# A two-pixel lookup table laid out by rows in place of columns, built from even and odd columns

## The edit

- An entry now holds a pixel and the one below it, and entries go along the rows; two entries in a row are again the four corners. The index becomes y * 256 + x, and the order of the four weights follows.
- Each pixel is multiplied once: one product takes the even columns of a row of pixels, one the odd ones. The normalization is folded into the weights (`wkvs`) and the bias, so ScalarE's pass over x falls away. VectorE evicts a bank of 512 columns in one instruction in place of two, into the second half of the entry ("a pixel as the one below"); ScalarE copies it into the first half of the entry one row up. The row between the image halves is stored by itself.
- T holds 4 rows of pixels in each of two slots. A store still moves 256 KB, in DRAM in pieces of two entries (512 bytes).
- In the plan the table takes 1.05 groups per step in place of 1.25 (16 steps), and pooling starts at group 77.6 in place of 80.1 and takes .36 in place of .31 groups per step (64 steps).
- The statistics' four handshake semaphores become one counter (left out below).

```diff
-HEAD_ENTRIES = H * W
+HEAD_ENTRIES = (H - 1) * W
...
-                    dve.tensor_tensor(wts[:, :, :, h, 2 * yr + xs].rearrange("p n s -> p s n"), by_half(wt[:, 1, yr, :]), by_half(wt[:, 0, xs, :]), ALU.mult)
+                    dve.tensor_tensor(wts[:, :, :, h, 2 * xs + yr].rearrange("p n s -> p s n"), by_half(wt[:, 1, yr, :]), by_half(wt[:, 0, xs, :]), ALU.mult)
...
-            st.done(dve.tensor_scalar(tmp[3][:, :], cell[:, 0, :], float(H), None, ALU.mult))
-            st.done(dve.tensor_tensor(tmp[4][:, :], tmp[3][:, :], cell[:, 1, :], ALU.add))
+            st.done(dve.tensor_scalar(tmp[3][:, :], cell[:, 1, :], float(W), None, ALU.mult))
+            st.done(dve.tensor_tensor(tmp[4][:, :], tmp[3][:, :], cell[:, 0, :], ALU.add))
...
 def stage_table(nc, name, home, ctx, sems, rate, x, ring, c, aff, aff_ready, table):
     m = Buffers(nc, name, ctx, home, sems)
+    TR = 4
+    SUB = HALF // TR
     xt = m.sb("x", [P, 2, CH])
-    xn = m.sb("xn", [P, 2, CH + 8])
-    T = m.sb("T", [P, 2, 2, HEADS, ROWS, 2, 2 * HD])
-    pad_ready = m.sem("pad_ready")
+    wkvs = m.sb("wkvs", [P, 2 * P])
+    shift = m.sb("shift", [P, P])
+    bias = m.sb("bias", [P, 2 * P])
+    T = m.sb("T", [P, 2, 2 * HEADS, TR, 2, 2, 2 * HD])
+    edge = m.sb("edge", [P, HEADS, 2, 2, 2 * HD])
     x_loaded = [m.sem(f"x_loaded{i}") for i in range(2)]
-    xn_ready = m.sem("xn_ready")
+    weights_ready = m.sem("weights_ready")
+    bias_summed = m.sem("bias_summed")
+    bias_ready = m.sem("bias_ready")
     ps_ready = m.sem("ps_ready")
     ps_free = m.sem("ps_free")
+    copied = m.sem("copied")
+    edge_copied = m.sem("edge_copied")
     t_stored = [m.sem(f"t_stored{i}") for i in range(2)]
-    table_v = [[t.rearrange("(x y) e -> x y e", x=W) for t in slot] for slot in table]
-    BANKS = 2 * ROWS
+    edge_stored = m.sem("edge_stored")
+    table_v = [[t.rearrange("(y m a) e -> m y (a e)", a=2, m=P) for t in slot] for slot in table]
+    at = lambda q, j: (TR * q + j) / ROWS
+    STORE = 16 * 2 * HEADS
     def sync(sp, pos, after):
         yield -1.2
         begin(sp, after)
+
+        def store(q):
+            first = 1 if q == 0 else 0
+            sp.wait_ge(copied, 2 * q + 1)
+            sp.wait_ge(ps_free, TR * (q + 1))
+            for s in range(2):
+                y = s * HALF + TR * q - 1 + first
+                for h in range(HEADS):
+                    sp.dma_start(table_v[pos["slot"]][h][:, y:y + TR - first, :],
+                                 T[:, q % 2, s * HEADS + h, first:, :, :, :].rearrange("p i a s c -> p i (a s c)")).then_inc(t_stored[q % 2], 16)
+
         for k in range(NCH + 1):
             if k < NCH:
                 yield k - 1.2
                 if k > 1:
-                    sp.wait_ge(xn_ready, k - 1)
+                    sp.wait_ge(ps_ready, (k - 1) * ROWS)
                 for s in range(2):
                     sp.dma_start(xt[s * C:(s + 1) * C, k % 2, :], half_rows(x, pos["image"], s, k * ROWS, ROWS)).then_inc(x_loaded[k % 2], 16)
-            for xh in range(2):
-                if k:
-                    yield k - 1 + (.6, 1.1)[xh]
-                    sp.wait_ge(ps_free, (k - 1) * BANKS + (xh + 1) * ROWS)
-                    for s in range(2):
-                        for h in range(HEADS):
-                            sp.dma_start(table_v[pos["slot"]][h][xh * P:(xh + 1) * P, (k - 1) * ROWS + s * HALF:k * ROWS + s * HALF, :],
-                                         T[:, xh, s, h, :, :, :].rearrange("p y x c -> p y (x c)")).then_inc(t_stored[xh], 16)
+            if k:
+                for q in (2 * k - 2, 2 * k - 1):
+                    yield at(q, TR + 1.5)
+                    store(q)
+        yield NCH + .4
+        sp.wait_ge(edge_copied, 2)
+        for h in range(HEADS):
+            sp.dma_start(table_v[pos["slot"]][h][:, HALF - 1, :], edge[:, h, :, :, :].rearrange("p a s c -> p (a s c)")).then_inc(edge_stored, 16)
         yield NCH + 1
-        for xh in range(2):
-            sp.wait_ge(t_stored[xh], NCH * 16 * 2 * HEADS)
+        for b in range(2):
+            sp.wait_ge(t_stored[b], SUB // 2 * STORE)
+        sp.wait_ge(edge_stored, 16 * HEADS)
     def scalar(act, pos, after):
+        for q in range(SUB):
+            b = q % 2
+            yield at(q, 4.2)
+            act.wait_ge(ps_free, TR * q + 3)
+            if q == 0:
+                act.activation(edge[:, :, :, 1, :], T[:, 0, HEADS:, 0, :, 1, :], ACT.Copy).then_inc(edge_copied, 1)
+            act.activation(T[:, b, :, 1:TR, :, 0, :].rearrange("p n i a c -> p n (i a) c"), T[:, b, :, 0:TR - 1, :, 1, :].rearrange("p n i a c -> p n (i a) c"),
+                           ACT.Copy).then_inc(copied, 1)
+            yield at(q, 5.2)
+            act.wait_ge(ps_free, TR * (q + 1))
+            if q == SUB - 1:
+                act.activation(edge[:, :, :, 0, :], T[:, b, 0:HEADS, TR - 1, :, 1, :], ACT.Copy).then_inc(edge_copied, 1)
+            else:
+                if q:
+                    act.wait_ge(t_stored[1 - b], (q + 1) // 2 * STORE)
+                act.activation(T[:, 1 - b, :, 0, :, 0, :], T[:, b, :, TR - 1, :, 1, :], ACT.Copy).then_inc(copied, 1)
+
+    def tensor(pe, pos, after):
         yield -.4
-        act.wait_ge(*aff_ready)
-        act.wait_ge(pad_ready, 1)
+        pe.wait_ge(weights_ready, 1)
+        pe.matmul(ring[:, 2, 0:P], shift[0:C, :], c["wkv"][0:C, 0, :], start=True, stop=True).then_inc(bias_summed, 1)
         for k in range(NCH):
-            yield k - .4
-            act.wait_ge(x_loaded[k % 2], (k // 2 + 1) * 32)
-            if k > 1:
-                act.wait_ge(ps_ready, (k - 1) * BANKS)
-            act.activation(xn[:, k % 2, 0:CH], xt[:, k % 2, :], ACT.Identity, bias=aff[:, 1:2], scale=aff[:, 0:1]).then_inc(xn_ready, 1)
-
-    def tensor(pe, pos, after):
-        for k in range(NCH):
-            for i in range(BANKS):
-                n, xh, r = k * BANKS + i, i // ROWS, i % ROWS
-                yield k + i / BANKS
-                if i == 0:
-                    pe.wait_ge(xn_ready, k + 1)
+            for r in range(ROWS):
+                n = k * ROWS + r
+                yield k + r / ROWS
+                if r == 0:
+                    pe.wait_ge(x_loaded[k % 2], (k // 2 + 1) * 32)
+                if n == 2:
+                    pe.wait_ge(bias_ready, 1)
                 if n >= RING:
                     pe.wait_ge(ps_free, n - RING + 1)
-                for sh in range(2):
-                    o = r * W + xh * P + sh
-                    mm = pe.matmul(ring[:, n % RING, sh * 2 * P:(sh + 1) * 2 * P], xn[:, k % 2, o:o + P],
-                                   c["wkv"][:, :, :].rearrange("p s c -> p (s c)"), start=True, stop=True)
+                for a in range(2):
+                    mm = pe.matmul(ring[:, n % RING, a * 2 * P:(a + 1) * 2 * P], xt[:, k % 2, r * W:(r + 1) * W].rearrange("p (m a) -> p m a", a=2)[:, :, a],
+                                   wkvs[:, :], start=True, stop=True)
                 mm.then_inc(ps_ready, 1)
     def vector(dve, pos, after):
         yield -.6
         begin(dve, after)
-        dve.memset(xn[:, :, CH:CH + 8], 0.0).then_inc(pad_ready, 1)
+        dve.wait_ge(*aff_ready)
+        dve.tensor_scalar(wkvs[:, :], c["wkv"][:, :, :].rearrange("p s c -> p (s c)"), aff[:, 0:1], None, ALU.mult)
+        dve.tensor_scalar(shift[:, :], c["ones"][:, :], aff[:, 1:2], None, ALU.mult).then_inc(weights_ready, 1)
+        yield -.2
+        dve.wait_ge(bias_summed, 1)
+        for s in range(2):
+            last = dve.tensor_tensor(bias[:, s * P:(s + 1) * P], ring[:, 2, 0:P], c["bkv"][:, :], ALU.add)
+        last.then_inc(bias_ready, 1)
+        dve.wait_ge(bias_ready, 1)
+        over = bias[:, :].rearrange("p (a n c) -> p a n c", a=1, c=2 * HD).broadcast_to([P, 2, 2 * HEADS, 2 * HD])
         for k in range(NCH):
-            for i in range(BANKS):
-                n, xh, r = k * BANKS + i, i // ROWS, i % ROWS
-                yield k + (i + 1.3) / BANKS
-                if r == 0 and k:
-                    dve.wait_ge(t_stored[xh], k * (16 * 2 * HEADS))
+            for r in range(ROWS):
+                n = k * ROWS + r
+                q, j = n // TR, n % TR
+                yield k + (r + 1.3) / ROWS
+                if j == 0 and q > 1:
+                    dve.wait_ge(t_stored[q % 2], q // 2 * STORE)
+                    dve.wait_ge(copied, 2 * (q - 1))
                 dve.wait_ge(ps_ready, n + 1)
-                for s in range(2):
-                    last = dve.tensor_tensor(
-                        T[:, xh, s, :, r, :, :].rearrange("p h x c -> p x h c"),
-                        ring[:, n % RING, :].rearrange("p (x s h c) -> p s x h c", x=2, s=2, h=HEADS)[:, s],
-                        c["bkv"][:, :].rearrange("p (a h c) -> p a h c", a=1, h=HEADS).broadcast_to([P, 2, HEADS, 2 * HD]),
-                        ALU.add)
-                last.then_inc(ps_free, 1)
```

(31 more changed lines are left out.)

## The computation

```python
qkv = einsum('bchw,oc->bohw', groupnorm(x), qkv_w) + qkv_b     # 4 heads of 16 channels
def g(yi, xi): return img[:, yi, xi] * valid(yi, xi)
k_sel = (g(y0, x0) * (wy0 * wx0) + g(y0, x1) * (wy0 * wx1)
       + g(y1, x0) * (wy1 * wx0) + g(y1, x1) * (wy1 * wx1))    # v_sel the same
```

## Baseline

| | us |
|---|---|
| median of 3 runs | 24102.25 |
| lowest, highest | 24084.38, 24194.98 |
| span of the profiled execution | 24065.0 |
| TensorE (PE) busy in it | 18870.9 (78%) |
| VectorE (DVE) busy | 15711.4 (65%) |
| ScalarE (ACT) busy | 11124.5 (46%) |
| GpSimd (POOL) busy | 16034.7 (67%) |

### Profiler output for the unedited kernel

One profiled execution on the slowest core, in us unless ns is written; L12 is line 12 of the kernel. 1 busy time (PEld: TensorE's weight loads), 2 busy tenths in 40 slices (PEclk: granted clock), 3 DMA queues, 4 the chain that ended last, 5 costly groups with the idle time before them and its releaser, 6 DMA issues. The chain is left out here.

```text
span 24065.0 us, 327089 instructions
## 1 busy us (share of the span) xinstructions
PE 18870.9 (78%) x113280; PEld 15515.5 (64%) x113280; DVE 15711.4 (65%) x28819; ACT 11124.5 (46%) x28782; POOL 16034.7 (67%) x16420
## 2 busy tenths in 40 slices
PE   5567567898778977798778987789777897768878
PEld 3456446787567765776657875677656776557756
DVE  7656567755777567765777657775677655565563
ACT  1334545444454544544444454544445444454542
POOL 1777777766777667766677676776677766777700
PEclk8778778999889988899889998899888998888999
DMA  7346354666647764576646676477655765445767
GB/s 210 76 114 187 112 143 120 207 200 202 156 128 229 214 174 128 172 228 198 181 126 193 210 213 157 124 214 207 191 137 145 232 196 161 121 113 161 209 187 229
DMA packets 2223736, 4153.52 MB, mean 173 GB/s; under 512 B 552816, under 2 KB 1471856, under 8 KB 2086896
## 3 DMA queue, kind: packets, MB, share of 16 engines
q1 hardware_dynamic: 1689776, 3055.54, 42.5%
q0 software_dynamic: 524288, 1074.79, 17.5%
q10 hardware_dynamic: 8000, 2.06, 0.1%
HBM read 2707.29 MB, written 1423.44 MB: 172 GB/s over the span
## 5 line engine op out<-in xcount | busy, mean ns | idle before, releaser
L1252 POOL DMA_INDIRECT at_G<-table,at_idxg x16384 | 15936.1, 973 | 6681.0 <-issue 4836.4
L1308 ACT ACTIVATE at_E<-at_S,at_mx 128x64 f32<-128x64 f32 x16384 | 4053.2, 334 | 1340.5 <-DVE at_mx L1423 1327.2
L1370 PE MATMUL kc_attention<-kc_ident,at_M 128*128 128x128 f32 x16384 | 2841.2, 345 | 1688.3 <-DVE at_M L1431 1687.8
L1458 DVE SCALAR_TENSOR_TENSOR at_x<-kc_attention,kc_pb,at_x 128x256 f32<-128x256 f32 x1024 | 495.1, 484 | 5270.7 <-PE kc_attention L1393 5045.1
L1370 PEld LDWEIGHTS kc_attention<-kc_ident,at_M 128*128 128x128 f32 x16384 | 2661.9, 254 | 1857.2 <-DVE at_M L1431 1735.0
L1362 PE MATMUL kc_attention<-at_vals,at_PT 128*128 128x68 f32 x16384 | 2307.7, 300 | 822.5 <-DVE at_S L1415 471.3
L1431 DVE TENSOR_TENSOR at_M<-at_G,kc_attention 128x2048 f32<-128x2048 f32 x1024 | 2333.9, 2279 | 874.6 <-DMA at_G<-table,at_idxg 801.2
L1314 ACT ACTIVATE at_KM<-kc_attention,kc_headmask 128x256 f32<-128x256 f32 x4096 | 1600.7, 473 | 2779.9 <-PE kc_attention L1370 2774.5
L1362 PEld LDWEIGHTS kc_attention<-at_vals,at_PT 128*128 128x128 f32 x16384 | 2227.5, 217 | 993.2 <-issue 491.0
L1385 PE MATMUL kc_attention<-at_KM,at_Qm 128*128 128x256 f32 x8192 | 2257.4, 425 | 297.8 <-ACT at_KM L1314 296.5
L1280 ACT ACTIVATE at_Qm<-kc_attention,at_qb 64x256 f32<-64x256 f32 x2048 | 958.6, 468 | 3307.3 <-PE kc_attention L1335 3294.2
(11 more groups left out here) (232 smaller groups left out, 28263.1 us busy)
## 6 DMA issues: line engine op xcount, KB each, us to landing
table<-tb_T SPq DMA_DIRECT2D x2048, 256.0 KB, 3.1
pl_mt<-pool_matrices SPq DMA_DIRECT2D x512, 596.0 KB
at_G<-table,at_idxg POOLq DMA_INDIRECT x16384
cv_xr<-x_padded SPq DMA_DIRECT2D x256, 640.0 KB
st_x<-in_x SPq DMA_DIRECT2D x256, 512.0 KB, 8.8
tb_x<-in_x SPq DMA_DIRECT2D x256, 512.0 KB, 6.2
at_x<-in_x SPq DMA_DIRECT2D x256, 512.0 KB
x_padded<-at_x SPq DMA_DIRECT2D x256, 512.0 KB, 5.7
```

The costliest lines, as they stand in the source:

```text
L1252: pool.indirect_dma_start(self.G[n % 2][:, i, :, :].rearrange("p a c -> p (a c)"), None, entries, bass.IndirectOffsetOnAxis(ap=self.idxg[n ...
L1308: last = act.activation(self.E[:, p, h, p2, :], self.S[:, p, h, p2, :], ACT.Exp, bias=self.mx[:, i:i + 1])
L1370: mm = pe.matmul(self.kt_ps[:, p * P:(p + 1) * P], self.M[:, corner, 0, p * 2 * HEADS:(p + 1) * 2 * HEADS, :].rearrange("p n d -> p (n d)" ...
```

## Expected

Gathers set the pace; TensorE bound pooling and mostly the table, then DMA the new table. Pooling's 20 us less the table's 11 is 9 us in seven passes, plus 20 to 40 in the first table: about 90, so 24010 us, range 23600 to 24420.

## Timing with the edit

The kernel now needs 1.5% less time.

The change took the kernel from 24106.92 to 23729.86 us (medians of four runs each); the ratio is 0.9851 with a 95% interval of 0.9828 to 0.9873. The spans of the two profiled executions, 24065.0 and 23736.2 us, differ by 329 us.

A forecast was written before the change was run, and what follows sets the result against it.

The forecast's parts named there:

- one term of the forecast, the table's: Groups in which a pass's table is made: 441 us against 430 before, so 11 us a pass go back.
- Gathers set the pace, and a stretch gains only as far as it had stalled them: Undisturbed, GpSimd's gathers take 20.6 us a group; groups take 21.5 us during the table and 23.1 in pooling.
- Pooling: Pooling groups, bound by TensorE: 524 us become 23 x 21.9 = 504, a gain of 20 us in each of seven passes.
- The first table, made alone: At the start of the run, the first table gains some 20 to 40 us.
- The table mostly so [bound by TensorE]: While the table is made, TensorE is mostly the bound, busy for 389 of 440 us; halved products save 128 us an image.
- DMA becomes the limit: about 375 us: New table stage, 16.8 groups: transfers need 340 to 405 us, VectorE and ScalarE wait for stores, about 375 us.
- The rival that the forecast named: Table stage: 512-byte stores cost what gathered rows cost, 430 us, ending at 24350 us; slower by over 0.5% had 0.28.

## Looking back

### Why the range held, and why the gain was four times the one forecast

The forecast was 24010 us, a gain of about 90, with a range from 23600 to 24420; measured were 23729.86 us, a ratio of 0.9851. The range held because it was wide: it left room for one term of the forecast, the table's, that came out with the wrong sign. The main cause is two separate savings of about equal rank. Pooling spread over 23 of a pass's 128 groups in place of 20 is worth 0.0078 of the time (put back alone: 0.9929), and VectorE's halved eviction of the table 0.0058 (each bank evicted twice: 0.9909). With both put back the ratio is 0.9996, so together they carry the gain.

**Gathers set the pace, and a stretch gains only as far as it had stalled them: right.** GpSimd's waits for VectorE's product of the gathered samples fell from 1503.0 to 1149.9 us over the run, 353 us. That is about the 329 us between the two profiled spans.

**Pooling: right in mechanism, and near in size.** The forecast was 20 us in each of seven passes, because the same work of TensorE is spread over more groups. The 21 groups from 80 to 101 went from 488.2 to 465.5 us, 23 us. With only the plan of pooling put back they took 490.8 us, and the kernel 23950.3 us. That TensorE is what holds these groups was not tested by itself; the waits fit it, for VectorE waited 206 of 487 us for TensorE there before (159.0 and 46.9 in its two longest waits).

**The first table, made alone: right.** It was to gain 20 to 40 us; the first pass's groups began to finish 28 us earlier.

**"The table mostly so [bound by TensorE]": wrong, and this is one of the two steps that failed.** TensorE was the busiest engine in the groups in which the table is made (57 to 80), 441 of 499 us, and the forecast took that for the bound. With the products doubled again TensorE was busy for 451 us, yet these groups took 487.1 us a pass, 6 more than after the change, and the kernel 23806.43 us. With the evictions doubled, and products left halved, they took 498.2 us and the kernel 23882.66, where 498.8 us were before. VectorE was busy for only 363 of the 499 us, less than TensorE. But its program runs in order: evictions stand in it ahead of the product that frees the tiles for the next gathers. An additional VectorE instruction of the same size that holds no PSUM bank brought 492.0 us a pass and 23874.1 us, so most of that cost is VectorE's own time. These costs are each taken from the new kernel and need not add: 17 us for evictions and 6 for products, less 12 for shorter pieces, make 11 of the 18 us that a pass gained here; no run shows where the rest comes from. The Trainium skill says in "Perfetto Trace Analysis", Identifying the Most-Contended Engine, that the share of time with matmuls is a poor measure of how near TensorE is to its limit. These runs agree as far as they go: 67 us more of matmul time in the stretch (451 in place of 384) cost 6 us a pass.

**"DMA becomes the limit: about 375 us", so that the table gives back 11 us a pass: wrong in size, and in sign for the stretch.** The forecast gave the new stage 375 us for 16.8 groups, because its transfers need 340 to 405. The price of the pieces was within the bounds. A packet takes 104.8% x 275 us x 16 engines / 131930 = 35 ns in the first table after the change, loads of 8 KB included (mean size 81.60 MB / 131930 = 619 bytes), and 98.7% x 245 x 16 / 37554 = 103 ns with 2 KB pieces (2210 bytes): 17.7 and 21.5 bytes per ns, where 15 to 20 were assumed. The table's own pieces, sorted out of the trace by size, took 27.7 ns for 512 bytes and 86.4 ns for 2 KB. But the sum of the packets' times was taken for the stage's time, as if shares ended below 1. Packets of one engine overlap: in a pass's table, 357 us from the first to the last eviction, the share was 1.03, so 368 us of packet time passed in 357. VectorE and ScalarE did wait for stores, 94 us in the stretch of groups 57 to 80, yet the gathers were hardly held up: GpSimd's wait for VectorE was 13 us there, 32 before. The forecast comes to 375 + 6.2 x 20.6 = 503 us for the 23 groups from 57 to 80, and they took 481.1; for before it comes to 430 + 3 x 20.6 = 492, and they had taken 498.8. The Trainium skill warns in the same section of "Perfetto Trace Analysis" that the occupancy of the DMA engines misleads. The share of 104.8% here bears that out. The fear had a core: with the table's rows placed in DRAM so that each piece is 2 KB the kernel took 23652.27 us, so the short pieces (or their places in DRAM) cost about 0.4%, 12 us a pass.

**The rival that the forecast named** (the stage at 430 us and 24350 us in all, because the short pieces cost what gathered rows cost) did not come. By the forecast's own terms it would be 24395 us, 55 us more in each of seven passes. A 512-byte piece took 27.7 ns, against 33 for a gathered row before (19.8% x 400 us x 16 / (19.55 MB / 512 bytes)), packets overlapped, and the stage took 358 us as a mean.

The table's error, 18 us gained in place of 11 lost, is 29 us a pass (22 in the new stage, 7 in the old). In seven passes that is 200 us, most of the 280 us between forecast and result.

### What to carry to other kernels

Where one engine's in-order program feeds the pace-setter, look for what the pace-setter waits for (here GpSimd on VectorE's product), and cost a change by the instructions that stand ahead of that product, even on an engine that is busy for less of the time than another. Spreading a stage that holds up the pace over more of its steps can gain with no instruction saved: it was worth 0.0078 here, beside a neighbour planned shorter to make room (whether it gains without that room was not run). A DMA share that sums packet times is no ceiling at 1: compare bytes per us with a stretch that moved more.

### What the runs showed of the hardware beyond what was expected

- Stores in 512-byte pieces and loads together moved 297 GB/s in the first table, and 339 GB/s with the stores in 2 KB pieces, at shares of 104.8% and 98.7% of 16 engines. "DMA: Bandwidth & Descriptors" in the Trainium skill (Specifications) puts the smallest transfer for line rate at 512 bytes. In this kernel pieces of that size, as they lie in DRAM, are still slower than 2 KB, and the measurement decides.
- The products left over grew dearer: 422 ns on average in place of 397, so that halving them saved 2044.1 - 1169.0 = 875 us of TensorE's busy time and not 1022. In windows of the first table, before and then after, the granted clock fell from 0.97 to 0.79, a mix of its two levels (2.4 and 1.2 GHz), while TensorE was busy for 233 and then 185 of 270 us:

```profile
150.00:420.00 270.00, 232.68 (x1015) 177.32 (x1013) 254.11 (x635) 27.76 (x14) 0.00 (x0) 0.97 0.80 263
```

```profile
150.00:420.00 270.00, 184.57 (x613) 125.07 (x611) 185.55 (x323) 66.26 (x64) 0.00 (x0) 0.79 1.03 289
```

  The new way of reading the columns does not explain it: with the same products each made twice, the granted clock there was 0.97 again, and a product took 385 ns on average.

```profile
150.00:420.00 270.00, 244.12 (x1093) 200.47 (x1092) 185.21 (x321) 64.92 (x62) 0.00 (x0) 0.97 1.02 285
...
L402 PE MATMUL kc_ring<-tb_wkvs,tb_x 128*128 128x256 f32 x8192 | 1934.8, 385 | 120.0 <-DVE tb_T L428 103.9
```

- In the first table VectorE was the limit before (254 of 270 us busy), and the double eviction alone brought it from 273 back to 296 us, of 303 before.
